# Three float32r products in place of one float32 product, in two layers of a graph network on one core

## The chip, the core and the metric

The kernel runs on one core of a Trainium2 chip. The metric is the time on the device, in microseconds; less is better. TensorE is PE, VectorE is DVE, ScalarE is ACT, GpSimd is POOL, SyncE is SP. In a profile "PEld" is PE's load of weights, and an engine's name with a q is its sequencer: "SPq" rows are DMAs that SP issues.

## What is computed

The input is layer-normalised and passed through a relu, and three graph layers follow on 100,000 nodes of 128 features, with 25,000 edges sorted by their target. Each layer ends in a batch norm over all nodes. Layer 1 has 256 outputs, layer 2 256, layer 3 128:

```python
def _graph_conv(x, src, dst, ew, Wrel, brel, Wroot, n):
    agg = jax.ops.segment_sum(ew[:, None] * x[src], dst, num_segments=n)
    return agg @ Wrel + brel + x @ Wroot
...
h = _bn(jax.nn.relu(_gcn_conv(xn, src, dst, edge_weight, W1, b1, n)), g1, be1)
h = _bn(jax.nn.relu(_graph_conv(h, src, dst, edge_weight, Wrel2, brel2, Wroot2, n)), g2, be2)
h = _bn(jax.nn.relu(_graph_conv(h, src, dst, edge_weight, Wrel3, brel3, Wroot3, n)), g3, be3)
...
x = x + _L0_gnn_ref(h, ...)
```

## The kernel before

**Tiles.** Nodes are worked in 98 tiles of 1024 (`W`, two column blocks of `CW` = 512), the edges in 49 chunks of 512. Features lie on the 128 partitions; 256 features are two blocks (`kb` = 2). A batch norm is folded into the next layer's weights and bias (`fold`), so a layer is matmul, relu, statistics, store.

**Dense layers.** `dense_layer` (L970) does all nodes as if they had no edge. For each tile: SP loads it into one of four buffers (`hi`, L989), PE multiplies (L1023), ACT evicts with a relu (L1035) from two PSUM banks that alternate from one product group (`u`) to the next, DVE takes the statistics (L1046), SP stores (L993). In layer 2 (`split`) a float32 product is replaced by three float32r products: DVE casts the tile to `top` (L1065) and subtracts to get `rest` (L1067); PE adds top x top weights, rest x top weights and top x rest weights. Layer 3 uses plain float32 products, each of them two PE instructions in the profile.

**Edges.** `edge_layer` (L1079) does one chunk of edges in stages: POOL gathers rows (L1175), PE turns them (L1187, in layer 3 L1203), the source's layer is made again (`source`, L1208, `source_z`, `source_relu`, `affine`), DVE multiplies by the edge weight (`cf`, loaded as a row that is spread over 128 partitions, L1136, L1283) and scans to running sums (L1295), PE multiplies by the relation weights (`rel` L1219 in layer 2, within `dst` in layer 3), and `dst` (L1235, L1240) adds the target's own part, `hd_in` times `wfold`, with a mask. In layer 2 the relation's result is also turned and stored as a table (L1254, L1341, L1154).

**Order.** No scheduler: each engine's program is a software pipeline (`pipeline`, L106). A stage has a lag, the number of positions that it stands behind the first; a position is one node tile, and every second position an edge chunk comes too (`NS` = 4 buffers for tiles, `ES` = 2 for chunks). At a position an engine runs the streams in the order of the list given to `side_by_side`, and each stream its stages in their order, in place; a wait holds up all that stands behind it. In layer 2 the dense load has lag 8 (`late`), the split 8, the products 9 (`ahead`), the statistics 10, the store 12. In layer 3 load and products both have lag 8. A load waits until the products of the tile four before have left the buffer. Edge lags, in chunks, are `l_turn` to `l_out` (L1089); SP's load of a chunk's target tile and mask has lag `l_dst`.

## Time and profile before

| | us |
|---|---|
| median of 3 runs (lowest, highest) | 3633.05 (3629.38, 3633.41) |
| the profiled execution, its own time | 3622.51 |
| its span | 3620.7 |
| layer 2, PE's first to last instruction of the dense products | 1200.5 to 2286.5 |
| layer 3, the same | 2327.4 to 3081.7 |
| PE busy (share of the span) | 2994.7 (83%) |
| DVE | 2400.4 (66%) |
| ACT | 1847.3 (51%) |
| POOL | 1327.9 (37%) |

The shares of the span mix stages: setup and norm, layer 1, layer 2, layer 3 and the output, each with its own limit. Layers 2 and 3 run one after the other, with a fold between them.

### The profile page before, as it was taken

The numbers are of one execution on the slowest core, as the hardware profiler recorded it, in microseconds if no ns is written. First come the engines' busy times: TensorE is split into PE (matmuls) and PEld (weight loads), VectorE is DVE, ScalarE is ACT, GpSimd is POOL, SyncE is SP. The second block draws the span as 40 slices with busy tenths as digits, with TensorE's granted clock in tenths as the row PEclk, the third lists the DMA queues.
The fourth block names the chain that finished last, engine by engine and source line by source line (L and its number), as shares of the span: only waits on it lengthen the run. The fifth ranks groups of instructions, "written<-read, shape, count | busy, mean of one in ns | idle before, by whom it ended". The sixth has DMA issues, their size and how long they took to land. (4 is left out here: it accounts for less than half of the span.)

```text
span 3620.7 us, 48909 instructions
## 1 busy us (share of the span) xinstructions
PE 2994.7 (83%) x11465; PEld 1790.7 (49%) x11465; DVE 2400.4 (66%) x5337; ACT 1847.3 (51%) x3090; POOL 1327.9 (37%) x1194
## 2 busy tenths in 40 slices
PE   3666599999997699999999999599999999455543
PEld 2665344454543466666666666344444444333432
DVE  6998487887878688888888888444444444433332
ACT  4999366666765355555555555234444443233331
POOL 1657555555552322211121120132222221166476
PEclk9999799999999799999999999799999999555555
DMA  5998588998987899999999998599999999899997
GB/s 194 346 343 290 161 326 298 322 326 313 325 308 265 228 344 343 342 338 341 344 343 343 337 341 323 174 324 365 356 355 355 358 353 329 305 367 363 382 357 234
DMA packets 351688, 1154.88 MB, mean 319 GB/s; under 512 B 56409, under 2 KB 104050, under 8 KB 301442
## 3 DMA queue, kind: packets, MB, share of 16 engines
q1 hardware_dynamic: 285168, 1075.40, 79.1%
q0 software_dynamic: 62656, 77.70, 11.8%
q10 hardware_dynamic: 3794, 1.03, 0.1%
q8 instruction: 21, 0.34, 0.0%
q14 instruction: 49, 0.40, 0.0%
HBM read 638.65 MB, written 515.28 MB: 319 GB/s over the span
## 5 line engine op out<-in xcount | busy, mean ns | idle before, releaser
L1175 POOL DMA_INDIRECT l_ed_gathered<-agg_rows,pos_cols x392 | 415.0, 1059 | 1487.9 <-PE l_ps L1187 728.5
L1035 ACT ACTIVATE l_dn_ho<-l_ps,bias_fold 128x512 f32<-128x512 f32 x588 | 403.9, 687 | 493.0 <-PE l_ps L1023 492.9
L1046 DVE BATCH_NORM_STATS2 bn_stats_all<-l_dn_ho 128x512 f32 (+1 forms) x588 | 370.9, 679 | 90.7 <-ACT l_dn_ho L1035 90.7
L1526 POOL DMA_INDIRECT out<-out_rows_dst,out_cols x196 | 305.0, 1556 | 283.4 <-DMA out<-out_od_ot 187.8
L685 PE MATMUL l_ps<-l_dn_columns,w_fold 128*128 128x512 f32 x784 | 386.1, 618 | 25.1 <-ACT l_dn_ho L720 25.0
L1023 PE MATMUL l_ps<-l_dn_hi,wroot_fold 128*128 128x512 f32 x784 | 350.1, 599 | 18.3 <-DMA l_dn_hi<-h_dense 18.3
L1547 PE MATMUL out_ps<-ident,out_od_hi 128*128 128x128 f32 x784 | 190.5, 423 | 189.8 <-ACT out_od_hi L1535 189.8
L1023 PE MATMUL l_ps<-l_dn_top,wroot_top 128*128 128x512 f32 x784 | 328.3, 419 | 18.2 <-DVE l_dn_rest L1067 17.4
L1300 DVE BATCH_NORM_STATS2 bn_stats_all<-l_ed_ho 128x512 f32 (+1 forms) x147 | 97.0, 686 | 341.6 <-ACT l_ed_ho L1352 341.5
L1023 PE MATMUL l_ps<-l_dn_rest,wroot_top 128*128 128x512 f32 x784 | 309.2, 394 | 0.0
L798 POOL DMA_INDIRECT l_ed_src_rows<-h_rows,src_cols x196 | 202.7, 1034 | 280.5 <-PE l_ps L880 215.6
L1023 PE MATMUL l_ps<-l_dn_top,wroot_rest 128*128 128x512 f32 x784 | 305.5, 390 | 0.0
L597 ACT ACTIVATE norm_ln_ho<-norm_ln_x,norm_ln_nbias,norm_ln_rstd 128x128 f32<-128x128 f32 x784 | 301.8, 479 | 0.0
L609 PE MATMUL norm_ln_ps<-norm_ln_ho 128*128 128x130 f32 x1568 | 203.3, 283 | 117.5 <-ACT norm_ln_ho L597 117.5
L720 ACT ACTIVATE l_dn_ho<-l_ps,bias_fold 128x512 f32<-128x512 f32 x392 | 261.9, 692 | 68.0 <-PE l_ps L685 67.1
L1240 PE MATMUL l_ps<-l_ed_hd,wroot_fold 128*128 128x512 f32 x588 | 291.6, 618 | 0.0
L1563 DVE TENSOR_TENSOR out_od_ot<-out_ps,out_od_xt 128x512 f32<-128x512 f32 x196 | 135.3, 692 | 226.8 <-PE out_ps L1547 222.3
L1067 DVE TENSOR_TENSOR l_dn_rest<-l_dn_hi,l_dn_top 128x512 fp32r<-128x512 f32 x392 | 271.7, 693 | 13.4
L1547 PEld LDWEIGHTS out_ps<-ident,out_od_hi 128*128 128x128 f32 x784 | 152.0, 221 | 228.9 <-ACT out_od_hi L1535 172.1
L1352 ACT ACTIVATE l_ed_ho<-l_ps,bias_fold 128x512 f32<-128x512 f32 x147 | 101.0, 687 | 312.2 <-PE l_ps L1240 312.2
L1023 PEld LDWEIGHTS l_ps<-l_dn_hi,wroot_fold 128*128 128x128 f32 x784 | 150.3, 192 | 209.4 <-issue 184.0
L639 POOL DMA_INDIRECT h_rows<-map_values,out_cols x196 | 189.6, 967 | 171.9 <-issue 157.8
(215 smaller groups left out, 5502.8 us busy)
## 6 DMA issues: line engine op xcount, KB each, us to landing
h_dense<-l_dn_ho SPq DMA_DIRECT2D x196, 1024.0 KB, 10.1
l_dn_hi<-h_dense SPq DMA_DIRECT2D x196, 1024.0 KB, 10.1
l_dn_rows<-h_rows SPq DMA_DIRECT2D x98, 520.0 KB, 6.6
h_rows<-norm_ln_ho SPq DMA_DIRECT2D x97, 520.0 KB, 4.3
h_dst<-l_ed_ho SPq DMA_DIRECT2D x98, 512.0 KB, 6.3
l_ed_hd<-h_dst SPq DMA_DIRECT2D x98, 512.0 KB
h_dense<-l_dn_ho SPq DMA_DIRECT2D x98, 512.0 KB, 10.1
out_od_hi<-h_dense SPq DMA_DIRECT2D x98, 512.0 KB, 14.7
```

The lines of the kernel that those rows point to most:

```text
L597: ins = act.activation(ho[:, j, g, 0:C], xt[:, j, g, :], ACT.Relu, bias=nb[:, j, g:g + 1], scale=rs[:, j, g:g + 1])
L609: ins = pe.matmul(ps[:, 0, 0:TC], ho[0:rows, j, g, 0:C], ho[0:rows, j, g, :], start=first and g == 0, stop=final and g == G - 1, skip_grou ...
L685: pe.matmul(ps[:, 2 + u % 2, 0:CW], wfold[1][:, 0, m * C:(m + 1) * C], hc[:, j % 2, c * CW:(c + 1) * CW], start=True, stop=True).then_inc( ...
L720: act.activation(ho[:, j, m, c * CW:(c + 1) * CW], ps[:, 2 + u % 2, 0:CW], ACT.Relu, bias=bfold[1][:, m:m + 1]).then_inc(rl[j], 1)
L1023: ins = pe.matmul(o, a, b, start=t == 0, stop=t == len(terms) - 1)
L1035: act.activation(ho[:, j, m, c * CW:(c + 1) * CW], ps[:, u % 2, 0:CW], ACT.Relu, bias=bf[:, m:m + 1]).then_inc(rl[j], 1)
L1046: dve.bn_stats(stats[:, m, (i * NS + j) * CH + c, :], ho[:, j, m, c * CW:(c + 1) * CW]).then_inc(st[j], 1)
L1067: dve.tensor_tensor(rest[:, j % 2, k, cc], x_u, top_u.bitcast(FP), ALU.subtract).then_inc(spl[j], 1)
L1175: pool.indirect_dma_start(tg[:, j, g, :], None, tab[n - 1][:, :], bass.IndirectOffsetOnAxis(ap=pos_c[:, t:t + 1], axis=0)).then_inc(gat[j] ...
L1240: ins = pe.matmul(o, a, b, start=False, stop=t == len(terms) - 1, skip_group_check=n == 2)
L1526: pool.indirect_dma_start(out[:, :], bass.IndirectOffsetOnAxis(ap=out_c[0:rows, t:t + 1], axis=0), rows_dst[0:rows, t, :], None, compute_o ...
L1547: ins = pe.transpose(ps[0:P, bank0 + (j % 2) * banks + b, g * C:(g + 1) * C], hi[:, j, e:e + P], ident[:, :])
```

## The change

- `dense_layer`: `split` now holds for layer 3 too. ACT makes the tops, in between its relus (two casts behind each of the last two product groups of a tile); DVE makes the rests alone, over the loaded tile `hi`. The products stand two positions behind the load (`ahead` = 10), in layer 2 one more than before, in layer 3 two more.
- `edge_layer`, layer 2: the products of the sums and of the target's tile are made of three float32r products each. ACT casts, DVE subtracts (`sum_top`, `sum_rest`, `hd_top`, `hd_rest`); the target's tile is loaded one chunk position earlier, the mask by a stage of its own.
- `edge_layer`, layer 3: the edge weights are no longer loaded as a spread row. DVE copies the chunk's four columns (`weights`), PE spreads them with four transposes into PSUM (`spread`), and DVE multiplies from there.
- The folds make the parts of the weights for layer 2's relation and for layer 3's root as well. Buffers are moved: `ones`, `zero_row`, `moments` are given up earlier, the weight columns are kept.

```diff
-        wparts = [sb(f"wroot2_{n}", [C, 2, H1], FR) for n in ("top", "rest")]
+        wparts = [None, None] + [[sb(f"wroot{n}_{part}", [C, 2, k * C], FR) for part in ("top", "rest")] for n, k in ((2, 2), (3, 1))]
+        wrel_parts = [sb(f"wrel2_{part}", [C, 2, H1], FR) for part in ("top", "rest")]
...
-            spl = ph.slots("dn_split", NS)
-            split = n == 2
-            ahead = late + split
+            tp, spl = ph.slots("dn_top", NS), ph.slots("dn_rest", NS)
+            split = True
+            ahead = late + 2 * split
             hi = ph.sb("dn_hi", [C, NS, kb, W])
             if split:
-                top, rest = (ph.sb(f"dn_{x}", [C, 2, kb, W], FR) for x in ("top", "rest"))
+                top, rest = ph.sb("dn_top", [C, 2, kb, W], FR), hi.bitcast(FR)
+                w_top, w_rest = wparts[n]
...
-                        wait_use(pe, spl[j], i, 2 * kb * CH)
+                        wait_use(pe, spl[j], i, kb * CH)
...
-                                     ((w_top, top[:, j % 2]), (w_top, rest[:, j % 2]), (w_rest, top[:, j % 2]))]
+                                     ((w_top, top[:, j % 2]), (w_top, rest[:, j]), (w_rest, top[:, j % 2]))]
...
+                def relu(u):
+                    m, c = divmod(u, CH)
+                    def evict(i, j):
+                        if u == 0:
+                            wait_use(act, sto[j], i - 1, 16)
+                            wait_use(act, st[j], i - 1, per)
                         wait_use(act, mm[j], i, per, u + 1)
                         act.activation(ho[:, j, m, c * CW:(c + 1) * CW], ps[:, u % 2, 0:CW],
                                        ACT.Relu, bias=bf[:, m:m + 1]).then_inc(rl[j], 1)
-                return NS, [(ahead, relu)], None
+                    return evict
+                def tops(c):
+                    def cast(i, j):
+                        if c == 0:
+                            wait_use(act, got[j], i, 16)
+                        i2, j2 = before(i, j, 2, NS)
+                        wait_use(act, mm[j2], i2, per, per - CH + c + 1)
+                        for k in range(kb):
+                            cc = slice(c * CW, (c + 1) * CW)
+                            act.activation(top[:, j % 2, k, cc], hi[:, j, k, cc], ACT.Copy).then_inc(tp[j], 1)
+                    return cast
+                stages = []
+                for u in range(per):
+                    stages.append((ahead, relu(u)))
+                    if split and u >= per - CH:
+                        stages.append((late, tops(u - per + CH)))
+                return NS, stages, None
...
-            def vector_split(dve):
-                def parts(i, j):
...
-                        dve.tensor_copy(top_u, x_u).then_inc(spl[j], 1)
-                        wait_use(dve, spl[j], i, 2 * kb * CH, 2 * u + 1)
-                        dve.tensor_tensor(rest[:, j % 2, k, cc], x_u, top_u.bitcast(FP), ALU.subtract).then_inc(spl[j], 1)
-                return NS, [(late, parts)], None
+                def rests(i, j):
+                    for c in range(CH):
+                        for k in range(kb):
+                            cc = slice(c * CW, (c + 1) * CW)
+                            wait_use(dve, tp[j], i, kb * CH, c * kb + k + 1)
+                            dve.tensor_tensor(rest[:, j, k, cc], hi[:, j, k, cc], top[:, j % 2, k, cc].bitcast(FP), ALU.subtract).then_inc(spl[j], 1)
+                return NS, [(ahead + 1, statistics)] + ([(late, rests)] if split else []), end
...
+            cf = ph.sb("ed_coef", [C, slots, CW]) if n == 2 else None
+            cw = ph.sb("ed_weight_cols", [P, slots, EG]) if n == 3 else None
+            spr, cwc = ph.slots("ed_spread", slots), ph.slots("ed_weight_cols", slots)
...
+                s_top, s_rest, d_top = (ph.sb(f"ed_{x}", [C, kb, CW], FR) for x in ("sum_top", "sum_rest", "hd_top"))
+                d_rest = hd_in.bitcast(FR)
...
-                    sp.dma_start(cf[:, j, :], line(r_ew, k)).then_inc(in_b[j], 16)
+                    if n == 2:
+                        sp.dma_start(cf[:, j, :], line(r_ew, k)).then_inc(in_b[j], 16)
...
+                def load_mask(i, j):
+                    wait_use(sp, mm_d[j], i - 1, mb)
+                    sp.sem_inc(gate_m, 1)
+                    sp.dma_start(mk[:, j, :], by_chunk(r_neg_edge)[i * slots + j]).then_inc(in_m[j], 16)
...
-                stages = [(l_src, load_source), (l_sum, load_rows), (l_dst, load_dst)]
+                stages = [(l_src, load_source), (l_sum, load_rows), (l_dst - (n == 2), load_dst), (l_dst, load_mask)]
...
+                def products(parts, top, rest, k, m):
+                    mc = slice(m * C, (m + 1) * C)
+                    return [(w[:, k, mc], b[:, k, :]) for w, b in ((parts[0], top), (parts[0], rest), (parts[1], top))]
                 def rel(i, j):
                     i1, j1 = before(i, j, 1, slots)
                     for m in range(mb):
                         wait_use(pe, rl_d[j1], i1, mb, m + 1)
                         for k in range(kb):
-                            wait_use(pe, scn[j], i, kb, k + 1)
-                            ins = pe.matmul(ps[:, BD + m, 0:CW], wrel[n][:, k, m * C:(m + 1) * C], se[:, j, k, :],
-                                            start=k == 0, stop=k == kb - 1)
+                            wait_use(pe, s_rs[j], i, kb, k + 1)
+                            for t, (a, b) in enumerate(products(wrel_parts, s_top, s_rest, k, m)):
+                                ins = pe.matmul(ps[:, BD + m, 0:CW], a, b, start=k == 0 and t == 0, stop=k == kb - 1 and t == 2)
...
+                            terms = [x for k in range(kb) for x in products(wparts[2], d_top, d_rest[:, j], k, m)]
...
+                def spread(i, j):
+                    wait_use(pe, msg[j], i - 1, kb)
+                    wait_use(pe, cwc[j], i)
+                    for g in range(EG):
+                        ins = pe.transpose(ps[:, BW[j], g * P:(g + 1) * P], cw[:, j, g:g + 1].broadcast_to([P, C]), ident[:, :])
+                    ins.then_inc(spr[j], 1)
...
+                stages += [(l_src, spread)] if n == 3 else []
...
+                        weight = cf[:, j, :] if n == 2 else ps[:, BW[j], 0:CW]
+                        dve.tensor_tensor(xa[:, j, k, :], xa[:, j, k, :], weight, ALU.mult).then_inc(msg[j], 1)
...
+                def weights(i, j):
+                    wait_use(dve, spr[j], i - 1)
+                    dve.sem_inc(gate_w, 1)
+                    dve.tensor_copy(cw[:, j, :], ew_c[:, bass.ds((i * slots + j) * EG, EG)]).then_inc(cwc[j], 1)
+                def sum_rest(i, j):
+                    i1, j1 = before(i, j, 1, slots)
+                    wait_use(dve, mm_r[j1], i1, mb)
+                    for k in range(kb):
+                        wait_use(dve, s_tp[j], i, kb, k + 1)
+                        dve.tensor_tensor(s_rest[:, k, :], se[:, j, k, :], s_top[:, k, :].bitcast(FP), ALU.subtract).then_inc(s_rs[j], 1)
+                stages = [(l_rel, sum_rest)] if n == 2 else []
+                stages += [(l_dst, statistics)]
+                stages += [(0, weights)] if n == 3 else []
...
+                def sum_top(i, j):
+                    i1, j1 = before(i, j, 1, slots)
+                    wait_use(act, mm_r[j1], i1, mb)
+                    for k in range(kb):
+                        wait_use(act, scn[j], i, kb, k + 1)
+                        act.activation(s_top[:, k, :], se[:, j, k, :], ACT.Copy).then_inc(s_tp[j], 1)
+                stages = [(l_rel, sum_top), (l_dst, table_out(0))] if n < 3 else []
...
+            def vector_parts(dve):
+                def hd_rest(i, j):
+                    for k in range(kb):
+                        wait_use(dve, d_tp[j], i, kb, k + 1)
+                        dve.tensor_tensor(d_rest[:, j, k, :], hd_in[:, j, k, :], d_top[:, k, :].bitcast(FP), ALU.subtract).then_inc(d_rs[j], 1)
+                return slots, [(l_dst - 1, hd_rest)], None
+            def scalar_parts(act):
+                def hd_top(i, j):
+                    i1, j1 = before(i, j, 1, slots)
+                    wait_use(act, in_c[j], i, 16)
+                    wait_use(act, mm_d[j1], i1, mb)
+                    for k in range(kb):
+                        act.activation(d_top[:, k, :], hd_in[:, j, k, :], ACT.Copy).then_inc(d_tp[j], 1)
+                return slots, [(l_dst - 1, hd_top)], None
+            work = dict(sync=sync, gpsimd=gpsimd, tensor=tensor, vector=vector, scalar=scalar)
+            return (work, dict(vector=vector_parts, scalar=scalar_parts)) if n == 2 else work
...
-                if n == 1:
-                    w_top, w_rest = wparts
-                    link(dve.tensor_copy(w_top[:, :, :], folded[:, :, :]))
-                    link(dve.tensor_tensor(w_rest[:, :, :], folded[:, :, :], w_top[:, :, :].bitcast(FP), ALU.subtract))
+                if n in (1, 2):
+                    for (w_top, w_rest), w in ((wparts[n + 1], folded), (wrel_parts, wrel[2]))[:3 - n]:
+                        link(dve.tensor_copy(w_top[:, :, :], w[:, :, :]))
+                        link(dve.tensor_tensor(w_rest[:, :, :], w[:, :, :], w_top[:, :, :].bitcast(FP), ALU.subtract))
...
-            splitting, dense = dense_layer(ph, 2, 2, 2, h1, h2, ps)
-            side_by_side(ph, DI, [splitting, edge_layer(ph, 2, ps, ES), dense],
+            edges, edges_ahead = edge_layer(ph, 2, ps, ES)
+            side_by_side(ph, DI, [edges, dense_layer(ph, 2, 2, 2, h1, h2, ps), edges_ahead],
```

ACT, one period of layer 2 (an edge chunk and two node tiles); `l_dn_ho` rows are the relus of node tiles, `l_dn_top`, `l_ed_sum_top` and `l_ed_hd_top` the casts. Before:

```order
L1341 ACTIVATE l_ed_rows<-l_ps 128x512
L1352 ACTIVATE l_ed_ho<-l_ps,bias_fold 128x512 x2
L1341 ACTIVATE l_ed_rows<-l_ps 128x512
L1320 ACTIVATE l_ed_ho_src<-l_ps,bias 128x512 x2
L1327 ACTIVATE l_ed_xa<-l_ed_ho_src,bn_shift,bn_scale 128x512 x2
L1334 ACTIVATE l_ed_rel<-l_ps 128x512 x2
L1035 ACTIVATE l_dn_ho<-l_ps,bias_fold 128x512 x8
```

After, from the relation's eviction on:

```order
L1390 ACTIVATE l_ed_rel<-l_ps 128x512 x2
L1037 ACTIVATE l_dn_ho<-l_ps,bias_fold 128x512 x3
L1050 ACTIVATE l_dn_top<-l_dn_hi 128x512 x2
L1037 ACTIVATE l_dn_ho<-l_ps,bias_fold 128x512
L1050 ACTIVATE l_dn_top<-l_dn_hi 128x512 x2
L1438 ACTIVATE l_ed_hd_top<-l_ed_hd 128x512 x2
L1037 ACTIVATE l_dn_ho<-l_ps,bias_fold 128x512 x3
L1050 ACTIVATE l_dn_top<-l_dn_hi 128x512 x2
L1037 ACTIVATE l_dn_ho<-l_ps,bias_fold 128x512
L1050 ACTIVATE l_dn_top<-l_dn_hi 128x512 x2
L1415 ACTIVATE l_ed_sum_top<-l_ed_sum 128x512 x2
L1397 ACTIVATE l_ed_rows<-l_ps 128x512
```

Eight relus in a row have become groups of three and one with casts between, and the edge tile's casts stand between the two node tiles.

DVE, layer 2, from the source stage of a chunk to the end of the first node tile behind it. Before:

```order
L1274 TENSOR_TENSOR l_ed_hs<-l_ed_hs,l_ed_inv 128x512
L1277 TENSOR_TENSOR l_ed_hs<-l_ed_hs,l_ps 128x512
L1283 TENSOR_TENSOR l_ed_xa<-l_ed_xa,l_ed_coef 128x512 x2
L1295 SCALAR_TENSOR_TENSOR l_ed_sum<-l_ed_same,l_ed_sum,l_ed_xa 128x512 x2
L1046 BN_STATS bn_stats_all<-l_dn_ho 128x6 x4
```

After:

```order
L1354 TENSOR_TENSOR l_ed_sum_rest<-l_ed_sum,l_ed_sum_top 128x512 x2
L1342 BN_STATS bn_stats_all<-l_ed_ho 128x6 x2
L1313 TENSOR_TENSOR l_ed_hs<-l_ed_hs,l_ed_inv 128x512
L1316 TENSOR_TENSOR l_ed_hs<-l_ed_hs,l_ps 128x512
L1325 TENSOR_TENSOR l_ed_xa<-l_ed_xa,l_ed_coef 128x512 x2
L1337 SCALAR_TENSOR_TENSOR l_ed_sum<-l_ed_same,l_ed_sum,l_ed_xa 128x512 x2
L1067 BN_STATS bn_stats_all<-l_dn_ho 128x6 x4
L1078 TENSOR_TENSOR l_dn_hi<-l_dn_hi,l_dn_top 128x512 x4
L1428 TENSOR_TENSOR l_ed_hd<-l_ed_hd,l_ed_hd_top 128x512 x2
```

The rests of the node tile and of the edge tile now stand behind the source stage, the sums and the statistics of the same period; before, the tile's split stood ahead of them.

SP issues its DMAs in layer 2 in the order it had (source tile, inverse degrees, rows, target tile, mask, three stores, then node tiles); what moved there are the lags, and so what each waits for.

## Rows read from the trace of the kernel before

**Rows 1.** By stretch: PE, PEld, DVE, ACT, POOL busy (instructions); clock, DMA share, GB/s.

```profile
400.00:800.00 400.00, 367.52 (x1483) 196.05 (x1484) 313.71 (x590) 263.86 (x432) 222.91 (x209) 0.97 0.85 303
...
1300.00:2290.00 990.00, 990.00 (x3703) 639.41 (x3701) 859.39 (x1433) 525.45 (x808) 170.12 (x161) 1.00 0.93 335
...
2330.00:2700.00 370.00, 362.76 (x987) 164.78 (x986) 159.44 (x211) 145.84 (x215) 108.69 (x103) 0.99 0.99 344
```

**Rows 2.** Timeline of PE, layer 2: start us, us, the instructions.

```profile
1799.76 0.39 PE L1023 MATMUL l_ps<-l_dn_top,wroot_top 128*128 128x512 f32 x1
...
1809.14 0.39 PE L1023 MATMUL l_ps<-l_dn_top,wroot_rest 128*128 128x512 f32 x1
1809.38 0.60 PE L1254 MATMUL l_ps<-ident,l_ed_rel 128*128 128x128 f32 x4
1809.91 0.39 PE L1235 MATMUL l_ps<-l_ed_mask,ones_row 1*128 1x512 bf16 x1
...
1831.31 0.60 PE L1254 MATMUL l_ps<-ident,l_ed_rel 128*128 128x128 f32 x4
```

**Rows 3.** Timeline of PE, layer 3.

```profile
2708.28 0.39 PE L1235 MATMUL l_ps<-l_ed_mask,ones_row 1*128 1x512 bf16 x1
...
2712.13 0.60 PE L1203 MATMUL l_ps<-ident,l_ed_gathered 128*128 128x128 f32 x4
2712.57 1.88 PE L1208 MATMUL l_ps<-l_ed_hs,wroot_fold 128*128 128x512 f32 x4
...
2716.44 7.03 PE L1023 MATMUL l_ps<-l_dn_hi,wroot_fold 128*128 128x512 f32 x16
2723.40 0.39 PE L1235 MATMUL l_ps<-l_ed_mask,ones_row 1*128 1x512 bf16 x1
```

**Rows 4.** ACT: timeline of layers 1 and 2, then groups of instructions by line.

```profile
706.52 0.59 ACT L708 ACTIVATE l_dn_columns<-l_ps 128x512 f32<-128x512 f32 x1
707.00 1.27 ACT L720 ACTIVATE l_dn_ho<-l_ps,bias_fold 128x512 f32<-128x512 f32 x2
...
1809.58 0.69 ACT L1035 ACTIVATE l_dn_ho<-l_ps,bias_fold 128x512 f32<-128x512 f32 x1 [0.69 <-PE l_ps L1023]
1810.16 0.59 ACT L1341 ACTIVATE l_ed_rows<-l_ps 128x512 f32<-128x512 f32 x1
...
1817.65 1.51 ACT L1327 ACTIVATE l_ed_xa<-l_ed_ho_src,bn_shift,bn_scale 128x512 f32<-128x512 f32 x2
...
L1327 ACT ACTIVATE l_ed_xa<-l_ed_ho_src,bn_shift,bn_scale 128x512 f32<-128x512 f32 x196 | 147.7, 802 | 0.0
...
L895 ACT ACTIVATE l_ed_dst<-l_ps,bn_shift,bn_scale 128x512 f32<-128x512 f32 x49 | 37.9, 772 | 1.2 <-PE l_ps L880 1.2
```

**Rows 5.** Timeline of DVE, layer 2.

```profile
1805.61 0.69 DVE L1067 TENSOR_TENSOR l_dn_rest<-l_dn_hi,l_dn_top 128x512 fp32r<-128x512 f32 x1
1806.21 0.42 DVE L1065 CAST l_dn_top<-l_dn_hi 128x512 fp32r<-128x512 f32 x1
...
1817.08 0.69 DVE L1274 TENSOR_TENSOR l_ed_hs<-l_ed_hs,l_ed_inv 128x512 f32<-128x512 f32 x1 [0.83 <-DMA l_ed_inv<-row_inv_deg_src]
...
1818.50 1.29 DVE L1283 TENSOR_TENSOR l_ed_xa<-l_ed_xa,l_ed_coef 128x512 f32<-128x512 f32 x2
...
1822.07 2.45 DVE L1046 BATCH_NORM_STATS2 bn_stats_all<-l_dn_ho 128x512 f32 x4
```

**Rows 6.** Layer 2: SP's issues; issue to landing of the inverse degrees.

```profile
1826.15 0.35 SPq L989 DMA_DIRECT2D l_dn_hi<-h_dense  x1
...
1827.94 0.36 SPq L1128 DMA_DIRECT2D l_ed_inv<-row_inv_deg_src  x1
...
DMA to landing us min/median/max: 9.6/11.2/12.9
```

**Rows 7.** Layer 3: SP's load of a node tile; issue to landing of such.

```profile
2713.83 0.53 SPq L989 DMA_DIRECT2D l_dn_hi<-h_dense  x1
...
DMA to landing us min/median/max: 6.9/13.1/17.3
```

More of the change, by code:

```diff
@@ L1028, in scalar @@
             def scalar(act):
-                def relu(i, j):
-                    wait_use(act, sto[j], i - 1, 16)
-                    wait_use(act, st[j], i - 1, per)
-                    for u in range(per):
-                        m, c = divmod(u, CH)
+                def relu(u):
[4 more added lines that the diff above has]
+                            wait_use(act, st[j], i - 1, per)
                         wait_use(act, mm[j], i, per, u + 1)
@@ L1050, in end @@
                         dve.wait_ge(st[j], per * uses(NS, j))
[L1052 to L1069 removed]
+                def rests(i, j):
[5 more added lines that the diff above has]
+                return NS, [(ahead + 1, statistics)] + ([(late, rests)] if split else []), end
             work = dict(sync=sync, tensor=tensor, scalar=scalar, vector=vector, late=late)
[L1072 removed]
+            return work
         def edge_layer(ph, n, ps, slots):
@@ L1114, in edge_layer @@
                 inv = ph.sb("ed_inv", [C, slots, CW])
+                s_top, s_rest, d_top = (ph.sb(f"ed_{x}", [C, kb, CW], FR) for x in ("sum_top", "sum_rest", "hd_top"))
+                d_rest = hd_in.bitcast(FR)
+                s_tp, s_rs, d_tp, d_rs = (ph.slots(f"ed_{x}", slots) for x in ("sum_top", "sum_rest", "hd_top", "hd_rest"))
                 ag = ph.sb("ed_rel", [C, slots, 2, CW])
```

42 lines of the change are left out of this document (16 added, 26 removed).

## The prediction

> **What bounds the kernel now.** I read first the busy time by stretch [rows 1]. In layer 2's loop PE is busy 990.00 of 990 us, in layer 3's 362.76 of 370, both at the full granted clock; DMA is busy 0.93 and 0.99 of the time, DVE 87% and 43%, ACT 53% and 39%. So both layers are a steady row of PE work, and a microsecond taken from PE counts only until ACT, DVE or a load is late. Next I read one period (two node tiles and one edge chunk) on every engine. In layer 2 PE meets the edge chunk at 1809.38 and again at 1831.31: 21.93 us [rows 2]. In layer 3 it is 2708.28 to 2723.40, 15.12 us here and 15.09 on the mean of 50 [rows 3]. In what follows, E is PE's edge stretch of a period, D1 the node tile behind it, D2 the tile after that, and t = 0 the end of D2.
>
> **PE's part.** A plain float32 matmul is two instructions; 16 of them take 2716.44 to 2723.40, so 0.435 us each and 0.87 a product [rows 3]. Of float32r instructions 42 start from 1799.76 to 1809.14, one each 0.2288 [rows 2]; three make a product of 0.686. A product that is changed gives back 0.18 us. Layer 2 has 8 of them in E (four with h2's edge tile, four with the sums): 1.47 us. E is now 21.93 - 48 x 0.2288 = 10.95 and becomes 9.48; D1 and D2 stay 5.49 each (four product groups of 1.372). PE needs 20.46 us a period. Layer 3 has 8 in its two tiles: 6.96 becomes 5.49. It gets four transposes for the weights more, 0.44 us (2712.13 to 2712.57 [rows 3]): E becomes 8.16 + 0.44 = 8.60, and PE needs 14.09. If PE stayed the bound, 48 full periods would give 1.47 x 48 = 71 us and 1.00 x 48 = 48 us.
>
> **ACT's new casts, layer 2.** ACT gets 12 casts a period (8 of node tiles, 2 of the sums, 2 of the edge tile). No row shows a cast from SBUF on ACT. From below: a bare copy from PSUM, next start after 0.48 us [rows 4]. From above: the scaled operation out of SBUF, two of which end after 1.51, so the second starts after 0.71. It lasts 772 ns from PSUM and 802 from SBUF, so reading SBUF adds 0.03: I take 0.51, since the cast has neither bias nor scale. A page of the Trainium skill, "VectorE: DVE Perf Modes", section on the TRN2 errata, gives ScalarE 224 cycles plus one per element from SBUF against 172 from PSUM; by it the cast would last 0.61 us, and the sum would not change. In total ACT then has some 17 us of work in 21, but it runs in order. Behind D1's third relu stand two casts, the fourth relu, two casts, the two casts of the edge tile, and only then D2's first relu, which frees the PSUM bank of D2's third group (two banks alternate). From the end of D1's third group: 0.20 until ACT starts (1809.38 to 1809.58 [rows 2, 4]), relu 0.58, relu 0.58, six casts 3.06, last relu 0.69 to its end, 0.05 of signalling: 5.16. PE wants the bank after three groups, 4.12. Stall: 1.04 us a period, so a period of 21.50 by this chain. In E ACT catches up: it is through with D2's casts at t = 2.1, with the sums' casts and the first table copy at 3.7, and PE wants that copy at 3.9 (0.53 of transposes and the two groups of the edge tile).
>
> **DVE and the loads, layer 2.** DVE loses 8 casts of 0.42 a period and gets 4 subtractions, which start 0.60 apart from what follows [rows 5]: less work. But SP's queue is moved. Before, the load of D2's position waited for a product that PE had finished at the end of D1, and the edge loads for the next chunk followed it at once (1826.15 and 1827.94 [rows 6], 5.2 and 3.4 us ahead of E). With the products two positions behind the load, that load waits for the end of D2, and behind it in SP's queue stand the source tile and the inverse degrees. They are issued 5.4 us later in the period, the inverse degrees near t = 2.05 (0.25 allowed for the wait, and 1.8 from the load to them, as before). DVE reads these in E and already waits for them (0.83 us [rows 5]). From their landing DVE has 1.42 (source) + 3.57 (messages and scans) + 2.45 (statistics of a tile) + 2.45 (rests) + 1.22 (rests of the edge tile) + 0.1 = 11.2 us until the edge tile's parts are whole, and PE wants those at 0.53 of the next period (1809.38 to 1809.91 [rows 2]). So a period is at least 2.05 + landing + 11.2 - 0.53 = 12.7 + landing. The landing was 9.6 to 12.9, median 11.2 [rows 6], but behind the load and store of D1, which were issued shortly before and right behind three stores of the edge chunk; now those stores are done well before. What must pass is 2.5 MiB; at 335 GB/s [rows 1] that is 7.8 us, less the 1.8 of issues: 6.0, with nothing for start and completion. Between 6.0 and 11.2 I take 9.0, near the smallest that a row shows, because the gathers now run beside it. Period by this chain: 21.7. The later of the two counts: **21.7 us**, a gain of 0.23 x 48 = 11 us.
>
> **Layer 3.** No edge tile is cast here; ACT gets 8 casts in 14 us, DVE 8 subtractions and a small copy (DVE 43% busy before, about 80% after), both within the period. In order again: from D1's start, 0.20, a source relu 0.58, two scaled operations 1.42, relu 0.58, two casts 1.02, relu to its end 0.74: 4.54, where PE wants the bank at 4.12. Stall 0.41, period 14.50. The load of a node tile now has from the end of the same tile position one period ago until its first cast, some 14 us, where it had 17.7 (2713.83 to 2731.5, D1 of the next period [rows 3, 7]); landing 6.9 to 17.3, median 13.1 [rows 7], in a queue as full as now. The 256 KB of weights spread over 128 partitions is gone from each period: of 5.37 MB (by the tiles' sizes) 0.26, so at the rate of the loop before the engines need 14.4 us of the 14.5. I cost loads at nothing beyond the stall. The gain is (15.09 - 14.50) x 48 = **28 us**.
>
> **Ends.** The last node tile comes one position later in layer 2 (5.5 us more behind the last edge chunk) and two in layer 3 (5.5 us). The folds between the layers get a cast and a subtraction each, 0.43 + 0.6 us and a little less: 2 us together, on the path. Cost: 13 us. The moved buffers and the kept weight columns cost nothing: no instruction in a loop depends on them.
>
> **Sum.** -11 - 28 + 13 = -26 us on the profiled execution's 3622.51, 3596.5. The median of the runs, 3633.05, stands 10.5 us above that execution, so the forecast is **3607 us**.
>
> **Rivals.**
> The inverse degrees land late: the SP queue is the mechanism, and it decides from a landing of 9.5 us on, where layer 2's loss eats the rest (48 x (12.7 + 9.5 - 21.93) = 13). For it: the rows, whose smallest is 9.6, and DVE's wait before. Against: the queue ahead of it is shorter. With 10.2 a period is 22.9, the total 3663; with the median 11.2 it is 23.9, 3711. I put 3675.
> ACT's cast is as slow as the scaled operation (0.71): 1.20 more a period in layer 2 (six casts in the chain), 0.40 in layer 3 (two), so 21.50 + 1.20 = 22.70 and 14.90, together 37 - 9 + 13 = +41: 3674. Against it: the copy's row.
> Layer 3 is held by DMA (0.99 busy before) and by loads that come late for the casts: period 15.0 instead of 14.5, 24 us less gain: 3631, no difference. For it: DMA's share. Against it: PE never waited long for a load.
> Neither stall happens, since the engines slide against each other: 20.46 and 14.09: -71 - 48 + 13 = -106, 3527. Against it: two banks and one order leave no slack for it.
> The clock falls. In layer 1 PE is busy 367.52 of 400 us and is granted 0.97, in the two layers here 1.00 and 0.99 [rows 1]. With stalls in each period, 0.95 on 20.46 and 14.09 would add 1.0 and 0.7 a period, 82 us: 3689. The Trainium skill, "TensorE: Matmul & The Clock Gate", section on psum-queue depth-cycling, says that short idle times between matmul groups can make the clock swing between its levels; that is the direction of this rival, and layer 1's row bears out a small part of it at most.
>
> **How the numbers follow.** Forecast 0.47 (own range 3590 to 3625), late inverse degrees 0.27, slow casts 0.06, layer 3 held by DMA 0.10, no stall 0.07, clock 0.03. A measurement of this kernel can tell about 0.2% (7 us) from no change. Faster by more: nearly all of the forecast, the no-stall case and a little of the DMA case, 0.56. Same: most of the DMA case and the edges of its neighbours, 0.11. Slower: 0.33. The range leaves out the no-stall case and the worst of the late landings: 3570 to 3690.
>
> **What would show it.** Right: layer 2's period 21.5 to 21.9, with PE idle about 1 us before D2's third group, released by ACT's relu, or before the edge tile's product, released by DVE's rest; layer 3's period 14.5, dense groups of 0.686 a product; casts of 0.61 to 0.63 us. The late rival: DVE idle 4 us and more before the inverse degrees and a period of 22.5 or more. The slow cast: its mean near 0.8. DMA in layer 3: ACT or PE waiting for the node tile's load. What would make it wrong: float32r groups in E that start slower than 0.23 behind the mask's matmul, or a wait that I hold hidden, such as the mask's own load.

## The result, and the profile after

| | before | after |
|---|---|---|
| median, us (lowest to highest, runs) | 3633.23 (3629.38 to 3644.33, 8) | 3705.04 (3695.22 to 3715.04, 8) |
| ratio, 95% interval | | 1.0193 (1.0174 to 1.0212) |
| span of the profiled execution | 3620.7 | 3687.7 |
| between the aggregations of the statistics ahead of layer 2 and behind it | 1135.3 | 1214.3 |
| the same for layer 3 | 788.1 | 776.9 |
| layer 2's period, mean of the periods between 1400 and 2200 us | 21.93 | 23.86 |
| layer 3's period | 15.09 | 14.74 |

The change makes the kernel slower by 72 us. All of the loss is in layer 2 (+79 us); layer 3 gains 11, and the forecast of 3607 is missed by 98.

Busy time by stretch, kernel after, with the columns of [rows 1]; the third stretch is layer 3's loop where it lies now:

```profile
400.00:800.00 400.00, 367.98 (x1502) 196.96 (x1503) 318.45 (x598) 267.01 (x439) 224.16 (x211) 0.99 0.86 307
1300.00:2290.00 990.00, 902.16 (x3755) 659.56 (x3754) 757.24 (x1164) 729.18 (x1254) 160.89 (x163) 0.97 0.96 315
2400.00:2770.00 370.00, 349.50 (x1251) 204.29 (x1252) 268.98 (x415) 230.07 (x391) 107.09 (x108) 0.97 0.96 327
```

Layer 1 stands where it stood. In layer 2 PE, which was busy all the time, now is idle 9% of it, and no other engine has taken its place as the busy one: DVE has fallen from 87% to 76%, ACT has risen from 53% to 74% with its casts, and the DMA engines move fewer GB/s (315, not 335; their busy share is 0.96, not 0.93). So this looks like a wait, not like an engine that is full. The table of waits says whose (kernel after, 1400 to 2200 us; the columns are who waited for whom, us in all, times, longest):

```profile
DVE l_ed_hs L1313 <- DMA l_ed_inv<-row_inv_deg_src: 172.2, 33, 8.9
...
PE l_ps L1264 <- DVE l_ed_hd L1428: 42.9, 23, 5.0
...
PE l_ps L1023 <- ACT l_dn_ho L1037: 28.1, 33, 0.9
```

Three waits that the forecast names. PE stands idle 0.85 us a period for ACT's relu ahead of D2's third group, as forecast. (The idle time is counted from the modelled end of the product before, which lies 0.16 us behind the point at which the next one usually starts; in period length the stall is the 1.04 of the forecast, as the experiments show.) DVE waits 5 us a period for the inverse degrees, and PE then waits for DVE's rest of the edge tile: that is the first rival. One such period, SP (kernel after), where [rows 6] show that of before:

```profile
1831.59 0.35 SPq L990 DMA_DIRECT2D l_dn_hi<-h_dense  x1
1832.15 0.33 SPq L994 DMA_DIRECT2D h_dense<-l_dn_ho  x1
1832.67 0.35 SPq L1143 DMA_DIRECT2D l_ed_hs<-h_src  x1
1833.25 0.73 SPq L1145 DMA_DIRECT2D l_ed_inv<-row_inv_deg_src  x1
```

DVE in it, against [rows 5]:

```profile
1844.58 0.69 DVE L1313 TENSOR_TENSOR l_ed_hs<-l_ed_hs,l_ed_inv 128x512 f32<-128x512 f32 x1 [7.26 <-DMA l_ed_inv<-row_inv_deg_src]
...
1847.12 2.46 DVE L1337 TENSOR_TENSOR_SCAN l_ed_sum<-l_ed_same,l_ed_sum,l_ed_xa 128x512 f32<-128x512 bf16 x2
1849.49 2.45 DVE L1067 BATCH_NORM_STATS2 bn_stats_all<-l_dn_ho 128x512 f32 x4
1851.85 2.49 DVE L1078 TENSOR_TENSOR l_dn_hi<-l_dn_hi,l_dn_top 128x512 fp32r<-128x512 f32 x4
1854.24 1.29 DVE L1428 TENSOR_TENSOR l_ed_hd<-l_ed_hd,l_ed_hd_top 128x512 fp32r<-128x512 f32 x2
```

And PE, where [rows 2] had one unbroken row:

```profile
1828.35 0.50 PE L1023 MATMUL l_ps<-l_dn_top,wroot_top 128*128 128x512 f32 x1 [0.86 <-ACT l_dn_ho L1037]
...
1831.25 0.60 PE L1285 MATMUL l_ps<-ident,l_ed_rel 128*128 128x128 f32 x4
...
1853.20 0.60 PE L1285 MATMUL l_ps<-ident,l_ed_rel 128*128 128x128 f32 x4
1855.79 0.37 PE L1264 MATMUL l_ps<-l_ed_mask,ones_row 1*128 1x512 bf16 x1 [1.99 <-DVE l_ed_hd L1428]
...
1856.43 0.39 PE L1271 MATMUL l_ps<-l_ed_hd,wroot_top 128*128 128x512 f32 x1
1856.66 0.39 PE L1271 MATMUL l_ps<-l_ed_hd_top,wroot_rest 128*128 128x512 f32 x1
...
1859.24 0.63 PE L1271 MATMUL l_ps<-l_ed_hd_top,wroot_rest 128*128 128x512 f32 x1
1859.67 0.63 PE L1271 MATMUL l_ps<-l_ed_hd_top,wroot_top 128*128 128x512 f32 x1
```

The end of D2 at 1831.25 is t = 0. The node tile's load is issued 0.34 later, the inverse degrees 2.0 later. They land 11.3 after that (1844.55), DVE needs 11.0 from there to the edge tile's rest, and PE, which wanted it at 1853.74, starts at 1855.79. The last pairs of rows show a second cost: at 1856.43 one float32r matmul follows the other after 0.23 us, from 1858 on after 0.43. The granted clock has fallen to 0.50 of full speed, and it is back for the node tiles (columns as above, the clock is the third number from the end):

```profile
1858.00:1861.00 3.00, 3.00 (x8) 2.09 (x8) 3.00 (x6) 0.56 (x1) 0.00 (x0) 0.50 0.88 330
1866.00:1876.00 10.00, 9.14 (x40) 7.07 (x39) 8.95 (x13) 7.54 (x14) 1.25 (x2) 1.00 0.88 265
```

I added up the 32 whole periods between 1422 and 2186 us from PE's timeline; their mean is 23.86. A period without the wait at the mask takes 21.95 us, within 0.1. The wait adds 1.30 on the mean (22 of the periods have one, 0.61 to 4.99). In 9 of these 22, those with waits of 1.98 us and more, the period is longer by another 1.5 to 3.1 us than its wait explains, 0.59 on the mean of all: that is the slow clock. The granted clock falls once in each of these 9 periods, and in no other of the 32. The 13 with shorter waits (up to 1.57) leave 0.1 or less each, 0.03 on the mean. The window is somewhat worse than the layer: over all of layer 2 these waits add up to 60 us and the slow clock to 23, together near the 79 that the layer lost.

Issue to landing of the inverse degrees, 1400 to 2290 us, kernel after, where the last row of [rows 6] has before:

```profile
DMA to landing us min/median/max: 8.8/11.3/15.0
```

ACT's casts, groups by line, kernel after: busy, mean ns. The neighbours stand 0.52 us apart in the timeline (two casts and the next relu's start, 1823.92 to 1824.96), since an instruction's last 0.1 us lies under the next:

```profile
L1050 ACT ACTIVATE l_dn_top<-l_dn_hi 128x512 fp32r<-128x512 f32 x784 | 447.8, 623 | 64.3 <-DMA l_dn_hi<-h_dense 64.3
```

Layer 3, kernel after, two neighbouring periods of PE: 29.46 us for two, 14.73 each.

```profile
2688.56 0.39 PE L1264 MATMUL l_ps<-l_ed_mask,ones_row 1*128 1x512 bf16 x1
...
2718.02 0.39 PE L1264 MATMUL l_ps<-l_ed_mask,ones_row 1*128 1x512 bf16 x1
```

### The profile page after: what moved, and what is told of

Same layout as the page of the kernel before. It is cut to its first block and busy times, and to the rows that moved or that the text cites. A ratio compares the mean times of both kernels' runs of the same rounds, so it can differ in the third digit from the quotient of the medians.

```text
span 3687.7 us, 52591 instructions
## 1 busy us (share of the span) xinstructions
PE 2952.7 (80%) x12445; PEld 1961.1 (53%) x12445; DVE 2592.6 (70%) x5586; ACT 2316.6 (63%) x4070; POOL 1306.6 (35%) x1194
## 5 line engine op out<-in xcount | busy, mean ns | idle before, releaser
L1078 DVE TENSOR_TENSOR l_dn_hi<-l_dn_hi,l_dn_top 128x512 fp32r<-128x512 f32 x784 | 494.6, 687 | 144.9 <-ACT l_dn_top L1050 144.8
L1023 PE MATMUL l_ps<-l_dn_top,wroot_top 128*128 128x512 f32 x1176 | 501.0, 426 | 78.8 <-ACT l_dn_ho L1037 40.7
L1050 ACT ACTIVATE l_dn_top<-l_dn_hi 128x512 fp32r<-128x512 f32 x784 | 447.8, 623 | 64.3 <-DMA l_dn_hi<-h_dense 64.3
L1023 PE MATMUL l_ps<-l_dn_top,wroot_rest 128*128 128x512 f32 x1176 | 466.6, 397 | 0.0
L1023 PE MATMUL l_ps<-l_dn_hi,wroot_top 128*128 128x512 f32 x1176 | 466.3, 396 | 0.0
L1023 PEld LDWEIGHTS l_ps<-l_dn_top,wroot_top 128*128 128x128 f32 x1176 | 222.4, 189 | 190.6 <-ACT l_dn_ho L1037 83.2
L1617 ACT ACTIVATE out_od_hi<-out_od_hi,bn_shift,bn_scale 128x1024 f32<-128x1024 f32 x98 | 121.5, 1239 | 216.4 <-DMA out_od_hi<-h_dense 216.4
L609 PEld LDWEIGHTS norm_ln_ps<-norm_ln_ho 128*128 128x128 f32 x1568 | 184.2, 191 | 137.2 <-ACT norm_ln_ho L597 137.2
L1023 PEld LDWEIGHTS l_ps<-l_dn_hi,wroot_top 128*128 128x128 f32 x1176 | 222.7, 189 | 57.5 <-issue 12.2
L1023 PEld LDWEIGHTS l_ps<-l_dn_top,wroot_rest 128*128 128x128 f32 x1176 | 222.4, 189 | 53.7
```

What stands on the lines that cost most here:

```text
L609: ins = pe.matmul(ps[:, 0, 0:TC], ho[0:rows, j, g, 0:C], ho[0:rows, j, g, :], start=first and g == 0, stop=final and g == G - 1, skip_grou ...
L1023: ins = pe.matmul(o, a, b, start=t == 0, stop=t == len(terms) - 1)
L1050: act.activation(top[:, j % 2, k, cc], hi[:, j, k, cc], ACT.Copy).then_inc(tp[j], 1)
L1078: dve.tensor_tensor(rest[:, j, k, cc], hi[:, j, k, cc], top[:, j % 2, k, cc].bitcast(FP), ALU.subtract).then_inc(spl[j], 1)
```

## The experiments

**The theory** after this reading is that in layer 2 SP's queue brings the inverse degrees late, DVE passes that on to PE's edge stretch, and that all else is small. The **rivals** are that the parts themselves cost what was lost (casts, rests, PE), or that the place of the parts in DVE's and ACT's order, behind the node tile's work, is the cause, or that the clock is. The kernel before was run again beside each group of runs, and its median was 3632.94, 3632.59 and 3629.41 us.

**Source loads ahead.** In layer 2 the load of the source tile and of the inverse degrees gets a stream of its own, which stands ahead of the node tiles' stream, at the position of D2:

```diff
-                stages = [(l_src, load_source), (l_sum, load_rows), ...
+                stages = [(l_sum, load_rows), ...
...
+            def sync_source(sp):
+                def at(i, j):
+                    if j % 2 == 0:
+                        ahead_of[0](i, j // 2)
+
+                return 2 * slots, [(2 * l_src, at)], None
...
-            side_by_side(ph, DI, [edges, dense_layer(ph, 2, 2, 2, h1, h2, ps), edges_ahead],
+            side_by_side(ph, DI, [edges, source_ahead, dense, edges_ahead],
```

> The changed kernel, with one thing moved: in layer 2 SP issues the loads of the source tile and of the inverse degrees ahead of the node tile's load that waits for the end of D2, not behind it. Theory A (the loss is SP's queue: the inverse degrees land late, DVE idles, and its rests hold PE up): DVE's wait for the inverse degrees goes from 172 us in 800 to under 20, PE's wait for the edge tile's rests goes, layer 2's period falls from 23.9 to about 22.0 (what the undisturbed periods of the changed kernel take), and the time is 3615, 90 below the changed kernel. Theory B (DVE and ACT are simply too full, or DMA is): the wait moves to another place, the period stays above 23, the time above 3665.

Measured: 3622.13 us (3613.88 to 3629.01), ratio 0.9963 (0.995 to 0.9976). The period is 21.95 in all 36 of the window; PE waits for ACT alone, the clock stays up. Stretch 1400 to 2200, then the waits in it:

```profile
1400.00:2200.00 800.00, 769.39 (x3285) 566.60 (x3284) 680.32 (x1022) 634.33 (x1094) 155.90 (x144) 1.00 1.00 341
```

```profile
PE l_ps L1023 <- ACT l_dn_ho L1037: 30.6, 36, 0.9
DVE l_ed_hs L1316 <- DMA l_ed_inv<-row_inv_deg_src: 26.7, 37, 1.6
```

This is theory A, with a wait of DVE somewhat above its 20 us (26.7) and a time 7 us above its 3615. So the place of two loads in the queue is worth 83 us (3705 to 3622). The landing itself did not shorten: median 11.1 from the new place. What PE still waits for is the chain on ACT, 0.85 us of idle time a period, and through all of it the granted clock stays at 1.00.

**Parts ahead of the node tiles.** The changed kernel with one line of order: on ACT and DVE the edge tile's cast and rest come before the node tile's work of the same position.

```diff
-            side_by_side(ph, DI, [edges, dense_layer(ph, 2, 2, 2, h1, h2, ps), edges_ahead],
+            dense = dense_layer(ph, 2, 2, 2, h1, h2, ps)
+            side_by_side(ph, DI, [edges, edges_ahead, dense],
```

> The changed kernel, where ACT's casts and DVE's rests of the edge tile (layer 2) stand ahead of the node tile D1 and not behind it. Theory A in the form that I hold: two chains behind the late inverse degrees end at the same time, the rests of the edge tile and those of the sums one tile further; with the first made short the second still holds PE, so the period stays 23.5 to 24 and the time 3695 to 3710. A rival form (only the edge tile's rests matter): period 21.5, time 3600.

Measured: 3637.31 us (3625.72 to 3673.45), ratio 1.0015 (0.9989 to 1.0041): neither number. Waits, 1400 to 2200:

```profile
DVE l_ed_hs L1313 <- DMA l_ed_inv<-row_inv_deg_src: 154.8, 35, 8.5
...
PE l_ps L1246 <- DVE l_ed_sum_rest L1354: 45.0, 26, 3.7
...
PE l_ps L1264 <- DVE l_ed_hd L1428: 2.3, 2, 1.5
```

The wait for the inverse degrees is as long as in the changed kernel, and PE's wait has moved on to the rests of the sums. But the period is 22.6 on the mean and 20.9 where nothing waits, not 21.95: ACT's stall has gone with the same edit (no row of PE waiting for a relu). PE's waits themselves are no shorter than in the changed kernel, 1.35 us a period against 1.30; theory A was right in that. What the edit gained, 68 us, is ACT's stall (1.02 a period, 49 us) and most of the clock's falls (3 in this window where the changed kernel has 9). I had held the total too high since I let the stall stand.

The clock took longer waits here than in the changed kernel. In six periods PE waits 2.31 to 2.76 us for the sums' rests, in the middle of E, and the granted clock stays at 1.00; they lose 0.3 us or less beyond the wait. One of them, and the ten microseconds around it:

```profile
1789.51 0.47 PE L1246 MATMUL l_ps<-l_ed_sum_top,wrel_top 128*128 128x512 f32 x1 [2.75 <-DVE l_ed_sum_rest L1354]
```

```profile
1789.00:1799.00 10.00, 9.49 (x41) 7.69 (x42) 7.39 (x11) 5.70 (x11) 3.70 (x3) 1.00 0.94 301
```

**Both moves.** The stream order `[edges, edges_ahead, source_ahead, dense]`.

> Both moves. Theory A: nothing waits for the inverse degrees, and ACT's chain between two PSUM banks has four casts in place of six, 1.04 us less: period 21.0, 45 us less than the first move alone, 3570. If ACT's chain is not what makes the floor of 22.0, the time is that of the first move alone, 3615. If DVE's work is the bound (some 20 us with its gaps), 21.5 and 3590.

Measured: 3567.66 us (3560.52 to 3570.89), ratio 0.9812 (0.9787 to 0.9838). Stretch, and DVE's wait:

```profile
1400.00:2200.00 800.00, 800.00 (x3441) 594.89 (x3440) 701.08 (x1072) 665.39 (x1148) 140.11 (x140) 1.00 1.01 356
```

```profile
DVE l_ed_hs L1316 <- DMA l_ed_inv<-row_inv_deg_src: 75.6, 37, 3.0
```

PE is busy throughout, the period is 20.91: this kernel is faster than the one before by 65 us and than the changed one by 137. The step from the source loads ahead to both is 54 us, of which ACT's stall makes 50 (21.95 - 20.91 = 1.04 a period, the size that was forecast). It also gives PE's true need with the parts, 20.91, where the forecast added up 20.46.

**Layer 3 alone.** The changed kernel with the layer-2 functions of the kernel before:

```diff
-            edges, edges_ahead = edge_layer(ph, 2, ps, ES)
-            side_by_side(ph, DI, [edges, dense_layer(ph, 2, 2, 2, h1, h2, ps), edges_ahead],
+            splitting, dense = dense_layer_two(ph, 2, 2, 2, h1, h2, ps)
+            side_by_side(ph, DI, [splitting, edge_layer_two(ph, 2, ps, ES), dense],
```

> The kernel before with the change of layer 3 alone (its edge layer, its dense layer and the weights' parts). In the profiles layer 3 with its fold took 788.1 us before and 776.9 after, so all theories that put the loss in layer 2 expect 3633 - 11 = 3622. If layer 3's part in the loss is hidden (its loads disturbed by layer 2's end, or the output), it is 3633 or more.

Measured: 3618.14 us (3607.2 to 3628.21), ratio 0.9957 (0.9939 to 0.9974). Layer 3's part of the change is worth 15 us (3622 was expected), so layer 2's is worth 87 the other way.

**Which of the two loads.** Each of them alone ahead of D2's load, the other left in place. The diff is that of the first kernel; the second has `load_source` ahead, and `load_inverse` in the old place:

```diff
+                def load_inverse(i, j):
+                    wait_use(sp, mm_s[j], i - 1, 2)
+                    sp.dma_start(inv[:, j, :], line(r_isrc, i * slots + j)).then_inc(in_a[j], 16)
...
+                ahead_of[0] = load_inverse
```

> The changed kernel, with only the row of the inverse degrees taken out of its place in SP's queue and issued ahead of the second node tile's load; the source tile stays behind that load. In the changed kernel the source tile landed 8.3 us after its issue and the inverse degrees 11.4 to 13.3 (near 1519 and 1541 us), though issued right behind it. Theory (the landing of the inverse degrees alone sets when DVE starts on the chunk): DVE now waits for the source tile, issued 1.5 us after the end of the second node tile; 1.5 + 8.3 + 11.2 of DVE work = 21.0, and PE wants the parts at 22.5: no wait. Period 21.98 as with both loads ahead, 3622, range 3612 to 3635. Rival (the tile is as late as the row once it is the last of the two): landing 11, period (21.95 + 0.97 + 11 + 11.2)/2 = 22.6, with the clock's falls 3650 to 3665.

> The mirror image: the changed kernel with only the source tile ahead of the second node tile's load, the inverse degrees still behind it. They are issued 0.6 us earlier than in the changed kernel, which I count at 0.3 a period. Theory (their landing is what is late): period (21.95 + 1.45 + L + 11.2 - 0.53)/2 = 17.0 + L/2, with L of 11.3 to 12.5 a period of 22.7 to 23.3, and some 0.5 for the clock's falls behind waits of 2 us: 3665 to 3700. Rival (the tile is what is late, or the two together): 3622 to 3640.

Measured: inverse degrees ahead 3670.75 us (3663.81 to 3677.18), ratio 1.0114 (1.0085 to 1.0143); source tile ahead 3674.76 (3670.57 to 3679.54), 1.0121 (1.0096 to 1.0146). The first went as its rival said, and somewhat beyond (period 23.15, not 22.6); the second as its theory (23.26). DVE's timeline with the inverse degrees ahead:

```profile
1664.13 0.69 DVE L1318 TENSOR_TENSOR l_ed_hs<-l_ed_hs,l_ed_inv 128x512 f32<-128x512 f32 x1 [5.10 <-DMA l_ed_hs<-h_src]
```

and issue to landing of the source tile, with the inverse degrees ahead. In the changed kernel, with the inverse degrees right behind it, it was 8.0 to 9.6 (median 8.3, 1400 to 2200 us):

```profile
DMA to landing us min/median/max: 8.5/11.3/13.5
```

So it is no property of the row of inverse degrees. Whichever load stands last in this place lands some 11 us after its issue, and DVE needs both. The one that was moved ahead landed no sooner (medians 11.7 for the inverse degrees, 11.3 for the source tile); it only was issued sooner. Each move alone gives 30 to 34 us, both together 83.

**The kernel before, its loads one tile later.** One wait is changed, so that SP's queue stands still as long as it does in the changed kernel:

```diff
-                    wait_use(sp, mm[j], i - 1, per)
+                    if split:
+                        i3, j3 = before(i, j, 3, NS)
+                        wait_use(sp, mm[j3], i3, per)
+                    else:
+                        wait_use(sp, mm[j], i - 1, per)
```

> The kernel before, with one wait changed: in layer 2 the load of a node tile waits for the product three tiles before it instead of four, so that SP's queue, and the source tile and inverse degrees in it, are issued one node tile (5.4 us) later, as in the changed kernel. No float32r parts, no casts on ACT, PE as before. Theory (the place of these loads in the queue by itself costs the time): inverse degrees landed at 2.05 + 11.2 = 13.3 after the end of the second node tile, DVE idle before them rises from 0.83 us to 4 and more, PE waits for what DVE makes behind it; the period goes from 21.9 to between 22.4 and 24: 3655 to 3730, middle 3685. Rival (DVE of the kernel before has slack enough, or the float32r work is what makes the wait): DVE's idle time moves to this place only, 3633 within 7.

Measured: 3633.26 us (3625.98 to 3647.87), ratio 1.0007 (0.9991 to 1.0022). The theory as I had put it fell. SP's issues beside E's start at 1647.59 (first and last of the four), then the stretch, then the wait:

```profile
1647.94 0.35 SPq L993 DMA_DIRECT2D l_dn_hi<-h_dense  x1
...
1649.97 0.35 SPq L1132 DMA_DIRECT2D l_ed_inv<-row_inv_deg_src  x1
```

```profile
1400.00:2200.00 800.00, 800.00 (x2994) 516.53 (x2993) 705.74 (x1164) 427.39 (x656) 142.84 (x144) 1.00 1.00 341
```

```profile
DVE l_ed_hs L1278 <- DMA l_ed_inv<-row_inv_deg_src: 81.5, 28, 6.7
```

The loads are as late as in the changed kernel (2.4 us into E; landing 12.8 on the median), DVE's wait has doubled (81.5 us against 41.0), and PE waits for nothing. The late place costs only together with what the change hangs behind it. In the kernel before, DVE makes the splits of the next node tiles behind that wait, and PE never met them late; in the changed one it makes the edge tile's rest there too, behind the scans, a tile's statistics and its rests, and that is what PE waits for. The run with the parts ahead of the tiles bears this out from the other side: with the loads as late, PE's wait for the edge tile's rest goes from 42.9 to 2.3 us, and the product that now stands last behind the late load, the rests of the sums, takes its place with 45.0.

**DVE later, uncovered and covered.** 1.2 us more work on DVE behind the wait for the inverse degrees, in the changed kernel and in the one with both moves:

```diff
                     wait_use(dve, in_a[j], i, 32)
+                    for t in range(2):
+                        dve.bn_stats(spare[:, t, :], inv[:, j, :])
```

> The changed kernel, with 1.2 us of extra work on DVE (two statistics of the row of the inverse degrees into a spare buffer, 0.60 each) right behind the wait for the source tile and that row, so that everything DVE makes for PE behind it is 1.2 us later. Theory (PE's wait for the edge tile's rest closes a ring over two periods: PE's own stretch of 21.4 from that wait to the end of the second node tile, and 12.7 + landing from there to the rest): half of each added microsecond shows, so PE's wait at the edge tile's mask rises from 1.3 to 1.9 us on the mean of all periods, 29 us in 48, and with more of the clock's falls behind longer waits 3730 to 3765 in all. Rival (the forecast's sum, a period is 12.7 + landing): the whole of it shows, wait 2.5 on the mean, 58 us and the clock: 3765 to 3800. Rival (DVE has slack here): 3705.

> The same 1.2 us of extra work on DVE, at the same place, in the kernel with both moves. Theory: there DVE is busy 18.3 of 20.91 us and waits for the row for 2 us, PE for nothing; the work lies in DVE's slack: 3568, range 3560 to 3580, period 20.91. Rival (DVE's total or its order is near the bound there too): 0.3 to 1.2 a period, 3582 to 3625.

Measured: 3740.06 us (3737.8 to 3763.78), ratio 1.0322 (1.0285 to 1.036), and 3573.55 (3563.41 to 3582.69), 0.9835 (0.9817 to 0.9854). Waits of the first, and the stretches of the first and the second:

```profile
PE l_ps L1265 <- DVE l_ed_hd L1431: 52.7, 19, 6.9
```

```profile
1400.00:2200.00 800.00, 719.83 (x2951) 525.15 (x2951) 636.07 (x983) 571.00 (x981) 129.78 (x132) 0.96 0.94 305
```

```profile
1400.00:2200.00 800.00, 799.94 (x3438) 594.42 (x3437) 737.53 (x1146) 664.88 (x1148) 148.60 (x144) 1.00 1.01 356
```

Covered, the work costs 6 us, which these intervals can't tell from nothing (0.9787 to 0.9838 against 0.9817 to 0.9854), and PE stays busy. Uncovered, 35 us, 0.73 a period for 1.2 added. The total lies where the ring of two periods had it, well under the 58 of the forecast's sum. But its parts do not: PE's mean wait rose by 0.30 (1.30 to 1.59 over 31 whole periods), not by 0.6, and the slow clock by 0.22 (12 periods instead of 9), which is 0.52 of the 0.73. Over all of layer 2 the two account for more of it: waits of 78 us instead of 60, slow clock of 37 instead of 23. The ring holds in its direction, not to the number.

**Layer 2 alone, with both moves.** Layer 3 as in the kernel before.

> Both moves (parts before the node tiles, source loads ahead) in layer 2, layer 3 with the functions of the kernel before. Theory (the layers' gains add up, and layer 2's float32r parts are worth what the stall-free period says): both moves gave 3567.7 and layer 3 alone 14.8 less than before, so 3582.5, range 3574 to 3592; layer 2's period 20.9. Rival (the layers share something, such as the kept weight columns or the longer ends): below 3570 or above 3595.

Measured: 3579.07 us (3576.89 to 3579.7), ratio 0.9855 (0.9833 to 0.9878), period 20.92. It is 53.5 under the kernel before; with layer 3's 14.8 that gives 3564.3, and both in one kernel gave 3567.7. The layers add up, within what these medians can tell.

## Why the prediction was wrong

**The failed step** is the term "DVE and the loads, layer 2", and in it the landing of the inverse degrees, taken as 9.0. It was 11.3, the median that [rows 6] showed. The reason given for a smaller one, that fewer bytes stand ahead of it in SP's queue, has no support: the medians are 11.2 before, 11.3 after, 11.1 with the source loads ahead, 11.7 with the parts ahead, 11.3 with both moves, 11.4 with the source tile alone ahead, and 11.3 for the source tile when that was last. The shorter queue was an argument, and the row was a measurement.

**The price of a late landing** was wrong too, and hid it. "A period is at least 12.7 + landing" is the condition under which PE doesn't wait; it is not the period when PE does. A period in which PE waits ends later, so the next loads are issued later, but they also have a longer period to land in. With a steady wait the two legs share two periods: from the end of D2 to the rest 2.05 + 11.3 + 11.2 = 24.6, from the rest to the end of D2 21.95 - 0.53 = 21.4, half of the sum 23.0. The timeline bears out the mechanism in a rougher form: each of the six waits of 3 to 5 us (2.96 to 4.99) is followed by a period without one. 21.95 + 1.30 = 23.25 is the period by the waits alone. The rival's 23.9 for the median landing met the measured 23.86 by luck: a price near twice too high stood in for the clock.

**The clock** was the last rival, with 3 in 100, and it came as a part of the first: 0.59 us a period in the window of the timeline, 23 us of the 79 when all of layer 2 is added up. The Trainium skill, "TensorE: Matmul & The Clock Gate", section on psum-queue depth-cycling, says that short idle times between matmul groups can make the clock swing between its levels. These traces show that for the longer waits alone: with the source loads ahead PE stands idle 0.85 us in each of 36 periods, and the granted clock is 1.00 throughout. No run here takes the clock's fall away and leaves all else, so its share rests on the timeline.

**ACT's chain, layer 2: right.** Casts 0.52 apart (0.51 taken, from the bare copy of [rows 4]); stall 1.04 a period as forecast (0.85 as idle time), gone when the edge tile's casts left the chain. The floor with the stall is 21.95, not 21.50, because **PE's part** was sized low: PE's need is 20.91, not 20.46, measured where PE never waits. From there the change to [rows 2] is 1.02 us a period, not 1.47. Of the 0.45, 0.27 lies in the node tiles, where nothing was to change: from their second product's start to their end are 10.78 us before and 11.05 with both moves. The other 0.18 is in E, where with both moves the groups behind the mask's matmul begin with a product of 0.33 to 0.34 instead of 0.23, the sign that the prediction names under what would make it wrong. Why either is so, these runs don't say.

**Layer 3: the mechanism was right, the size off.** Period 14.74 instead of 14.50, so 17 us of gain and not 28, less the ends: 11 us in this trace, 15 in the run by itself. In the first of the two periods shown E took the 8.60 of the forecast (with the last 0.40 of its source product, which lies behind the first dense product's start), and the two tiles 6.14, where the forecast has 5.49 and a stall of 0.41. The stall left no idle row of PE; it shows as two product groups that start 0.2 to 0.3 us late while PE's weight loads wait for ACT's relu (18.9 us between 2500 and 3000). The loads did not hold it, as taken (from 2500 to 3000 us neither PE nor ACT waits for a node tile's load).

**The ends and folds** can be read as a rest only: 48 periods of layer 3 give 0.35 x 48 = 17, the stage shows 11, so 6 us against the 5.5 forecast.

**The sum, by what was measured**: layer 2 +79 where the forecast's terms make it -11 + 5.5 + 2, layer 3 -11 where they make it -28 + 5.5: 82 + 11, of the 98 that the median lies above the forecast; the rest is the spread between one profiled execution and the median of the runs.

**The rule that spoke for the first rival** was in the prediction: it decides from a landing of 9.5, and no landing in [rows 6] was below 9.6. That makes it the likeliest case, not one of 27 in 100. What the prediction missed besides is the cure: one order in a list and one stream.

## What to carry to other kernels

When a change lets a load wait for a later event, every load behind it in the same queue goes with it; list them, take the landing from the trace as it stands, and follow what the engine that needs it makes next for the bottleneck. A late load alone may cost nothing (here the kernel before took the same delay for free); it costs once a product that the bottleneck wants in the next period stands behind it in the same in-order engine. So put work that the bottleneck waits for ahead of work that it doesn't, on each engine: here two such moves turned +72 us into -65.

## What the runs showed of the hardware

- Issue to landing in a loaded loop hardly depended on what stood ahead in SP's queue: medians of 11.1 to 11.7 us for the load that DVE waits for, in ten kernels between 305 and 357 GB/s, and 12.8 in an eleventh, the kernel before with late loads.
- The source tile landed 8.3 to 9.5 us after its issue (medians of nine kernels) with the inverse degrees right behind it, and 11.3 in the two kernels in which it was issued apart from them. Why, these runs don't say.
- Waits of 2 us and more before a product could take TensorE from 2.4 to 1.2 GHz (granted clock 1.00 to 0.50), which added 1.5 to 3.1 us. In the changed kernel waits up to 1.57 us left the clock as it was, and all of 1.98 and more did not. The length of the wait doesn't decide it: with the parts ahead six waits of 2.31 to 2.76 us went without a fall, with DVE later there is one of 2.25 without and one of 1.85 with one. In the changed kernel the fall came anywhere from 2.0 us before the end of the wait (that of 4.99) to 1.8 us behind it (that of 1.99).
- ScalarE casts out of SBUF (128x512, float32 to float32r) lasted 623 ns on the mean and started 0.52 us apart; DVE's subtraction of two such tiles 687 ns at 0.60 apart.
